# A two-layer language-model tower: bulk weight loads held behind the first two embedding gathers, the pad fill moved and reshaped, and new instruction orders

## The chip, the cores and the metric

The kernel is one launch on one core of a Trainium2 chip. The engines are TensorE (PE, with its weight loads as PEld), VectorE (DVE), ScalarE (ACT), GpSimd (POOL) and SyncE (SP), which issues most transfers. The metric is the device time of one execution in microseconds; lower is better. The time before is the median of three runs.

## The reference, cut to what matters

Four sequences of 512 tokens pass through an embedding and two layers. All arithmetic is fp32.

```python
h = tok(x)                        # three tables, rows gathered by token id, gate softmax, projection
h = h + L0_attn(_layernorm(h))    # 8 heads of 16, kernelised linear attention
h = h + L0_ffn(_layernorm(h))     # weights merged per sequence: W + sum_e g_e * tv_W[e], 8 "task vectors"
h = h + L1_attn(_layernorm(h))    # 8 heads of 64, gated linear attention, causal
h = h + L1_ffn(_layernorm(h))     # top-2 of 8 experts, gelu MLP 128 -> 512 -> 128
# L0_ffn:
W1m = W1 + einsum('be,efd->bfd', g, tv_W1);  W2m = W2 + einsum('be,edf->bdf', g, tv_W2)
# L1_ffn:
dispatch_w, expert_idx = top_k(softmax(xf @ gate_w), 2)
out = sum over e of combine[:, e] * (gelu(xf @ w1[e] + b1[e]) @ w2[e] + b2[e])
```

(The norms' placement is the reference's; the excerpt is shortened.)

## The kernel before

**Work and stages.** `b` is one of four sequences, `T` = 4 tiles of 128 tokens each. The stages have one letter. T is embedding and token projection, A the norm and qkv of layer 0, B its feature maps, C its kv product and output, O its output projection, D the norm before the first MLP, H the merge of the task-vector weights, E the MLP, F the norm and projections of layer 1 (four head pairs), G its causal attention (16 chunks, numbered over all sequences), I the norm and router, R the ranking and the deal of tokens to experts, Z the tables of tiles per expert, X the load of dealt tiles, Q and K the expert tiles (39 of them in two phases: 17 from sequences 0 to 2, 22 with sequence 3's), W the scatter of expert outputs, M the load of these in token order, Y the final sum, U the store. L is the embedding gather of sequences 2 and 3.

**Order.** Every engine runs its list of `ORDER` strictly in turn. An entry `T1.0` is stage T, sequence (or tile, or chunk) 1, phase 0. Dependences between engines are semaphore waits in the sections (`wait(...)`), so an entry whose input is late holds everything behind it on its engine. PSUM banks go round in the order of the PE list (`RING` = 7, `room`).

**The opening.** SP issues the token ids, six small weights (`s_wtok`), five layer-0 weights (`s_w0`, L548), then the twelve loads of `s_w1` (L554): small ones, `tvb2` and `tvb1`, and last the task-vector tables `tv1` and `tv2` of 2 MB each; `tvb2` waits for POOL's zeroing of its tile (`s_const` 2). Then come seven loads of `s_w2` (L557, with `wq`, 1 MB) and seven of `s_w3` (L560). POOL makes `ident`, issues `gather(0)` (four indirect transfers of 128 rows of 900 B, L619), makes `mean`, zeroes `tvb1` and `tvb2`, makes `lnco`, issues `gather(1)`, makes small constants, and then runs its list: `L2.0`, `A0.1`, `L3.0` and so on. The line L1307 is the first operation of T phase 0 on DVE and waits for the sequence's gather. `T0.3` and so on are the transposes and products on PE. `H0.0` on PE is the first user of `s_w1`, `F0.4` the first of `s_w2`.

**The pad fill.** The dealt tokens go to a DRAM tensor `xs` of 16,512 rows of 129 fp32. Before any deal it is filled with ones, since tiles of an expert can hold rows that nobody wrote. POOL fills `lb` with ones in section L of the last sequence (L658, `s_qz`), and SP writes it out with 9 transfers of 128 pieces of 7,396 B (L565, `s_zero`). The fill's end is waited for by the first scan of layer 1 on DVE, because `lb` is its output (F phase 11, `b == 0`), and by the first deal on POOL (`R0.3`).

**The last stages.** `R` phase 3 issues 8 indirect writes per sequence on POOL (L740), `W` one per expert tile on the same queue (L748). `X` on SP waits for the deals of its phase and reads one tile per transfer (L578).

## Time and profile before

| | |
|---|---|
| median of 3 runs | 404.95 us (402.74 to 407.83) |
| the profiled execution | 402.74 us, span 401.1 us |
| mean granted TensorE clock | 0.955 of full |
| PE / PEld busy | 338.9 us (84%) / 257.6 us (64%) |
| DVE / ACT / POOL busy | 290.6 us (72%) / 199.1 us (50%) / 148.5 us (37%) |
| moved by DMA | 33.11 MB in 19,828 packets |

The page cuts the span into 40 slices of 10 us; a digit is the busy share in tenths.

```profile
PE   2670765899699999999999999993999999989980
DVE  1568969779978996699875989899974785332336
PEclk9996689999899999999999999997899999999995
DMA  5997970000000000000001901000012101332155
```

PE is nearly full from slice 11 to slice 38 but for one slice of 3 at 270 us. Before that DVE has the higher digits. The DMA row shows two blocks at the start: loads and gathers to about 33 us, and the pad fill to about 58 us.

### The profile page before, as it was taken

To read this page: it belongs to the slowest core of one execution; us is meant where nothing else is said; L and a number is where in the kernel's file an instruction comes from. 1 tells how busy PE (TensorE), PEld (TensorE's weight loads), DVE (VectorE), ACT (ScalarE), POOL (GpSimd) and SP (SyncE) were. 2 spreads that over 40 slices of the span, in tenths; PEclk is the share of its full clock that TensorE was granted. 3 is DMA by queue.
4 is the path that set the end of the run, shared out by engine and by line. 5 is a ranking of instruction groups with operands and counts; after the bars stand their busy time and mean duration, and the time that the engine had idled before them with its cause. 6 is when DMAs were issued, how large, how long until landed. Compare 5 with 4: busy or idle time off the path is not lost.

```text
span 401.1 us, 8303 instructions
## 1 busy us (share of the span) xinstructions
PE 338.9 (84%) x2525; PEld 257.6 (64%) x2525; DVE 290.6 (72%) x911; ACT 199.1 (50%) x424; POOL 148.5 (37%) x154
## 2 busy tenths in 40 slices
PE   2670765899699999999999999993999999989980
PEld 1330553657544786675976479852489999989970
DVE  1568969779978996699875989899974785332336
ACT  1225639655248269560343702335235875658762
POOL 6836503227220212111321027155420336377771
PEclk9996689999899999999999999997899999999995
DMA  5997970000000000000001901000012101332155
GB/s 130 328 397 253 415 319 1 0 3 0 2 0 2 0 2 2 1 2 0 2 2 57 356 22 42 2 25 28 27 43 61 49 28 51 93 97 76 42 187 157
DMA packets 19828, 33.11 MB, mean 83 GB/s; under 512 B 4779, under 2 KB 13363, under 8 KB 19401
## 3 DMA queue, kind: packets, MB, share of 16 engines
q1 hardware_dynamic: 16744, 26.52, 19.0%
q0 software_dynamic: 3040, 6.06, 4.8%
q8 instruction: 22, 0.36, 0.4%
q14 instruction: 22, 0.17, 0.1%
HBM read 18.78 MB, written 14.24 MB: 82 GB/s over the span
## 4 chain that ended last, share of the span: by engine, by line
PE 59%; DVE 18%; issue 9%; POOL 5%; DMA 4%; ACT 3%; SPq 2%; DVEq 0%; ACTq 0%; POOLq 0%
PE bank L1034 5%; PE bank L1045 5%; PE bank L940 5%; PE bank L969 4%; PE bank L953 4%; PE bank L992 4%; PE bank L985 3%; PE bank L977 3%; PE bank L907 3%; PE bank L887 3%; PE bank L934 3%; PE bank L901 3%; PE bank L925 3%; DMA arena<-in_tables,idx 2%; POOL arena L619 2%
## 5 line engine op out<-in xcount | busy, mean ns | idle before, releaser
L1249 ACT ACTIVATE ht<-bank,arena 128x128 f32<-128x128 f32 x156 | 43.9, 369 | 17.4 <-PE bank L1034 16.0
L740 POOL DMA_INDIRECT dealt<-xy,arena x32 | 31.5, 983 | 39.2 <-issue 24.7
L1045 PE MATMUL bank<-big,ht 128*128 x312 | 39.9, 277 | 0.9 <-ACT ht L1249 0.6
L1045 PEld LDWEIGHTS bank<-big,ht 128*128 128x128 f32 x312 | 37.0, 192 | 2.0 <-issue 1.9
L748 POOL DMA_INDIRECT experts_out<-arena x27 | 27.3, 1012 | 18.9 <-DVE arena L1727 13.1
L940 PE MATMUL bank<-xT_f,wq 128*128 128x512 f32 x64 | 30.4, 631 | 0.0
L1205 ACT ACTIVATE arena<-bank 128x512 f32<-128x512 f32 x12 | 6.8, 595 | 44.4 <-PE bank L961 42.8
L1723 DVE COPY w1s<-big 128x512 f32 x24 | 11.2, 468 | 16.5 <-PE bank L1034 9.9
L940 PEld LDWEIGHTS bank<-xT_f,wq 128*128 128x128 f32 x64 | 12.8, 204 | 15.8 <-issue 14.8
L1505 DVE TENSOR_TENSOR_SCAN lb<-la 128x512 f32<-128x512 f32 x16 | 19.6, 1225 | 2.2 <-ACT la L1191 2.2
L1526 DVE TENSOR_TENSOR arena<-bank,causal 128x512 f32<-128x512 f32 x32 | 20.1, 679 | 0.6 <-PE bank L953 0.6
L1034 PE MATMUL bank<-arena,w1s 128*128 128x128 f32 x136 | 17.8, 276 | 0.8 <-DVE w1s L1723 0.8
L953 PE MATMUL bank<-lb,la 64*128 64x128 f32 x256 | 17.8, 282 | 0.8 <-DVE la L1516 0.8
L781 PE MATMUL bank<-ident,arena 128*128 128x128 f32 x16 | 3.4, 354 | 17.7 <-DVE arena L1332 17.7
L619 POOL DMA_INDIRECT arena<-in_tables,idx x16 | 16.1, 1008 | 5.5 <-issue 4.2
L953 PEld LDWEIGHTS bank<-lb,la 64*128 64x128 f32 x256 | 15.3, 187 | 4.1 <-DVE lb L1512 1.5
L1210 ACT ACTIVATE arena<-bank 128x512 f32<-128x512 f32 x16 | 9.4, 595 | 16.6 <-PE bank L992 14.1
L969 PE MATMUL bank<-arena,vv 128*64 128x128 f32 x256 | 17.3, 278 | 0.0
L1034 PEld LDWEIGHTS bank<-arena,w1s 128*128 128x128 f32 x136 | 16.4, 192 | 1.0 <-DVE arena L1727 1.0
L730 POOL TENSOR_TENSOR arena<-arena 128x8 f32<-128x8 f32 x4 | 6.6, 1658 | 27.9 <-DVE arena L1540 22.9
L992 PE MATMUL bank<-wo,arena 128*128 128x128 f32 x128 | 16.9, 279 | 0.0
L992 PEld LDWEIGHTS bank<-wo,arena 128*128 128x128 f32 x128 | 15.4, 192 | 1.3 <-issue 1.2
(304 smaller groups left out, 884.0 us busy)
## 6 DMA issues: line engine op xcount, KB each, us to landing
dealt<-lb SPq DMA_DIRECT2D x9, 924.5 KB, 10.9
big<-in_tv SPq DMA_DIRECT2D x2, 2048.0 KB
big<-in_ew SPq DMA_DIRECT2D x16, 256.0 KB, 5.7
arena<-dealt SPq DMA_DIRECT2D x27, 64.5 KB, 1.9
wq<-in_wq SPq DMA_DIRECT2D x1, 1024.0 KB, 16.8
vv<-experts_out SPq DMA_DIRECT2D x2, 512.0 KB, 5.4
out<-h SPq DMA_DIRECT2D x3, 256.0 KB, 2.3
b2e<-in_eb SPq DMA_DIRECT2D x1, 512.0 KB
```

Of the source, the lines that this page charges most:

```text
L619: pool.indirect_dma_start(e_in[b][:, t, :], None, a["tables"], bass.IndirectOffsetOnAxis(ap=idx[:, b * T + t:b * T + t + 1], axis=0)).then ...
L740: pool.indirect_dma_start(xs, bass.IndirectOffsetOnAxis(ap=goal[b][:, k, t:t + 1], axis=0), xy[b % 2][:, k, t, :], None).then_inc(s_deal[b ...
L748: pool.indirect_dma_start(yo, bass.IndirectOffsetOnAxis(ap=at[:, D:XW].bitcast(I32), axis=0), at[:, 0:D], None, bounds_check=2 * B * S - 1 ...
L940: did(pe.matmul(p[:], wq[:, at * 512 + j * P:at * 512 + (j + 1) * P], xT_f[:], start=True, stop=True), "F.peq.%s%d" % (name, j), b)
L953: last = pe.matmul(half[m][:, j * P:(j + 1) * P], kk[rows, j, tk], qq[rows, j, tk], start=True, stop=True)
L969: last = pe.matmul(p[m * HD1:(m + 1) * HD1, j * P:(j + 1) * P], vv[:, c, (2 * j + m) * HD1:(2 * j + m + 1) * HD1], sim[k][:, m, j, :], sta ...
L992: last = pe.matmul(p[:, 0:D], oc[k][:, j, :], wo1[:, j, :], start=(j == 0), stop=(j == PAIRS - 1))
L1034: last = pe.matmul(p[:, c * P:(c + 1) * P], w1s[n % WAYS][:, c * P:(c + 1) * P], tiles(g, j, 1)[:, 0, 0:D], start=True, stop=True)
L1045: last = pe.matmul(p[:, 0:D], hid[n % DEEP][:, c * P:(c + 1) * P], big[:, bass.ds(e * FF + (E * FF + c * D), D)], start=(c == 0), stop=(c ...
L1249: last = act.activation(hid[n % DEEP][:, c * P:(c + 1) * P], of("K.up", n)[:, c * P:(c + 1) * P], ACT.Gelu, bias=eb1[:].rearrange("p e c - ...
L1505: did(dve.tensor_tensor_scan(lb[:, j, :], la[:, j, :], la[:, j, :], 0.0, ALU.add, ALU.bypass), "F.dves.sum%d" % j, b)
L1526: did(dve.tensor_tensor(sim[n % 2][:, m], of("G.qk%d" % m, n)[:].rearrange("p (a b) -> p a b", a=PAIRS), causal[:].unsqueeze(1).to_broadca ...
```

## The change

**Loads.** `tvb2`, `tvb1`, `tv1` and `tv2` leave the middle of the `s_w1` group and come last in it, behind a wait for `s_gather[1]` (all four transfers of sequence 1's gather landed) and for `s_const` 4. The `s_w2` and `s_w3` loads follow on the same queue, so they are behind that wait as well.

**POOL's opening.** `mean` and `lnco` are made ahead of the gathers, `gather(1)` follows `gather(0)` directly, and the zeroing of `tvb1` and `tvb2` comes after both. PE's product with `lnco` (L766) waits for `s_const` 2 in place of 4.

**The fill.** The ones are now 387 columns of `w1s[0]`, a tile that the experts' first-weight copy (K phase 0 on DVE) overwrites much later. Five transfers write pieces of 1,548 B, 43 per partition in all; SP waits for the landing of the last sequence's gather ahead of them. DVE's wait for `s_zero` moves from the first scan of F to the first K.

**Orders.** All five lists of `ORDER` are new. No instruction of the lists is added or removed. The passages that the prediction speaks of stand in the diff below.

```diff
-FILL = 9
+FILL = (9, 9, 9, 8, 8)
+FILL_W = 3 * XW
...
     "pool": (
-        "L2.0 A0.1 L3.0 B0.5 A0.3 A1.1 A1.3 O0.1 B1.5 D0.1 A2.1 A2.3 B2.5 A3.1 O1.1 H0.6 A3.3 D0.3 D1.1 E0.5 F0.1 "
...
-        "E3.5 F3.1 I2.1 R1.3 F3.3 R2.3 I3.1 W0.0 W1.0 R3.3 W11.0 W12.0 W7.0 W8.0 W13.0 W14.0 W17.0 W9.0 W3.0 W4.0 "
...
+        "L2.0 A0.1 L3.0 A0.3 B0.5 A1.1 A1.3 O0.1 B1.5 D0.1 A2.1 A2.3 B2.5 H0.6 D0.3 O1.1 D1.1 E0.5 A3.1 A3.3 F0.1 "
...
+        "F3.1 F3.3 R0.3 R1.3 I2.1 R2.3 I3.1 R3.3 W7.0 W0.0 W1.0 W2.0 W8.0 W9.0 W10.0 W11.0 W12.0 W14.0 W13.0 W15.0 "
...
     "pe": (
-        "T0.3 T0.5 T0.7 A0.2 T1.3 T1.5 T1.7 T2.3 A1.2 C0.0 C0.2 T2.5 O0.2 O0.4 T2.7 T3.3 A2.2 C1.0 D0.3 T3.5 H0.0 "
...
-        "F2.37 F2.5 R0.1 E3.3 G6.8 G7.8 G8.2 G8.0 G9.0 G8.5 G9.2 G10.2 G10.0 G8.4 G9.4 G9.5 G11.0 G10.5 I1.3 G10.4 "
-        "I1.5 G8.8 G11.4 G9.8 G10.8 G11.8 F3.3 R1.1 F3.7 F3.5 I2.3 F3.15 I2.5 F3.23 F3.31 R2.1 F3.13 F3.21 F3.29 "
-        "F3.37 G12.0 G13.0 G12.2 G13.2 G14.0 G12.5 G14.2 G12.4 G13.5 G13.4 G15.0 G14.5 G12.8 G14.4 G15.4 G13.8 Q0.0 "
-        "Q1.0 G14.8 K0.1 G15.8 K1.1 K2.1 K3.1 K0.3 K4.1 K5.1 K1.3 I3.3 K2.3 K3.3 I3.5 Q2.0 K4.3 K5.3 K6.1 Q3.0 R3.1 "
...
+        "T0.3 T0.5 T0.7 A0.2 T1.3 T1.5 T1.7 A1.2 C0.0 T2.3 C0.2 T2.5 O0.2 O0.4 T2.7 T3.3 C1.0 A2.2 D0.3 C1.2 H0.0 "
...
+        "F2.29 F2.37 E3.0 E3.1 G8.0 G9.0 E3.3 I1.3 I1.5 G8.2 G9.2 G10.2 G10.0 R0.1 G8.5 G8.4 G9.4 G9.5 F3.3 G10.5 "
+        "F3.7 F3.15 F3.23 G11.0 R1.1 G10.4 G11.4 F3.31 G8.8 G9.8 G10.8 G11.8 F3.5 F3.13 F3.21 F3.29 F3.37 I2.3 I2.5 "
+        "G12.2 G13.2 G14.2 G12.5 R2.1 G12.0 G13.0 G14.0 G15.0 G13.5 G12.4 G13.4 G12.8 G13.8 G14.5 G14.4 G15.4 G14.8 "
+        "G15.8 Q0.0 K0.1 K1.1 K2.1 K0.3 I3.3 Q1.0 K1.3 K2.3 I3.5 K3.1 K4.1 Q2.0 K5.1 K6.1 R3.1 Q3.0 K3.3 K4.3 K5.3 "
...
     "dve": (
-        "T0.0 T0.2 T1.0 T1.2 A0.0 A0.4 T2.0 B0.1 B0.3 B0.5 T2.2 A1.0 B0.7 T3.0 A1.4 C0.1 B1.1 C0.3 B1.3 O0.0 B1.5 "
...
-        "G10.1 I1.2 I1.3 E3.6 G11.1 I1.6 F3.0 I1.8 F3.2 G8.9 G9.9 G10.9 G11.9 R1.0 I2.0 R1.2 F3.9 I2.2 I2.3 F3.6 "
-        "F3.17 I2.6 F3.11 F3.25 I2.8 F3.33 R2.0 F3.19 F3.27 F3.35 R2.2 F3.14 F3.22 F3.30 F3.38 G12.1 G13.1 Z0.0 K0.0 "
...
+        "T0.0 T0.2 T1.0 A0.0 T1.2 T2.0 A0.4 B0.1 B0.3 B0.5 T2.2 B0.7 T3.0 A1.0 A1.4 C0.1 B1.1 B1.3 C0.3 B1.5 O0.0 "
...
+        "G9.1 E3.4 I1.6 E3.6 F3.0 G10.1 F3.2 R0.2 I1.8 R1.0 G11.1 F3.9 F3.17 F3.25 R1.2 F3.11 F3.33 G8.9 F3.19 F3.27 "
+        "G9.9 G10.9 G11.9 F3.35 I2.0 F3.6 F3.14 F3.22 F3.30 I2.2 F3.38 I2.3 I2.6 I2.8 R2.0 R2.2 G12.1 G13.1 G14.1 "
...
         yg = [x.rearrange("p (t k c) -> p t k c", k=2, t=T) for x in (
             qkv[:].rearrange("p t c -> p (t c)")[:, 0:2 * T * D], vv[:].rearrange("p t c -> p (t c)")[:, 0:2 * T * D],
             vv[:].rearrange("p t c -> p (t c)")[:, 2 * T * D:], la[:].rearrange("p a b -> p (a b)")[:, 0:2 * T * D])]
-        ones = lb[:].rearrange("p a b -> p (a b)")
+        ones = w1s[0][:, 0:FILL_W]
 
         big = sb("big", [P, 2 * E * FF])
         tv1 = big[:, 0:E * FF].rearrange("p (i f) -> p i f", i=E)
@@ -547,10 +548,11 @@
                              (bo0, row("bo0", D)), (lngb0, a["lngb0"])):
                 sp.dma_start(dst[:], src).then_inc(s_w0, 16)
             for dst, src in ((g1t, a["g1t"]), (g2r, a["g2r"]), (gcol, a["gcol"]), (w1t, a["w1t"]), (w2t, a["w2t"]),
-                             (tvb2[0:P:J, :], a["tvb2"]), (tvb1[0:P:J, :], a["tvb1"]), (b1t, a["b1t"]),
-                             (b2w, row("b2", D)), (sel, a["sel"]), (tv1, a["tv1"]), (tv2, a["tv2"])):
-                if src is a["tvb2"]:
-                    sp.wait_ge(s_const, 2)
+                             (b1t, a["b1t"]), (b2w, row("b2", D)), (sel, a["sel"])):
+                sp.dma_start(dst[:], src).then_inc(s_w1, 16)
+            sp.wait_ge(s_gather[1], 16 * T)
+            sp.wait_ge(s_const, 4)
+            for dst, src in ((tvb2[0:P:J, :], a["tvb2"]), (tvb1[0:P:J, :], a["tvb1"]), (tv1, a["tv1"]), (tv2, a["tv2"])):
                 sp.dma_start(dst[:], src).then_inc(s_w1, 16)
             for dst, src in ((wq, a["wq"]), (wo1, a["wo1"]), (bq1, a["bq1"]), (bv1, row("bv1", HEADS1 * HD1)),
                              (bo1, row("bo1", D)), (gam, a["gam"]), (causal, a["causal"])):
@@ -559,10 +561,12 @@
                              (b2e, a["eb2"].rearrange("e d -> (e d)").rearrange("(o n) -> o n", o=1).to_broadcast([P, E * D]))):
                 sp.dma_start(dst[:], src).then_inc(s_w3, 16)
 
+            sp.wait_ge(s_gather[B - 1], 16 * T)
             sp.wait_ge(s_qz, 1)
-            part = xs.rearrange("r c -> (r c)").rearrange("(k p j) -> k p j", k=FILL, p=P)
-            for k in range(FILL):
-                sp.dma_start(part[k], ones[:, 0:ROWS * XW // P // FILL]).then_inc(s_zero, 16)
+            part = xs.rearrange("r c -> (r c)").rearrange("(p k j) -> p k j", p=P, j=FILL_W)
+            for i, n in enumerate(FILL):
+                k = sum(FILL[:i])
+                sp.dma_start(part[:, k:k + n, :], ones.unsqueeze(1).to_broadcast([P, n, FILL_W])).then_inc(s_zero, 16)
 
             def section_X(q, ph):
                 f, j, m = BATCHES[q]
@@ -624,18 +628,18 @@
             pool.wait_ge(s_ident, 1)
             pool.affine_select(out=ident[:], in_=ident[:], compare_op=ALU.not_equal, fill=1.0, base=0,
                                pattern=[[-1, P]], channel_multiplier=1).then_inc(s_ident, 1)
-            pool.wait_ge(s_idx, 16)
-            gather(0)
             pool.memset(mean[:], -1.0 / D).then_inc(s_ident, 1)
+            pool.memset(lnco[:], 1.0 - E * LN_MERGE).then_inc(s_const, 1)
             pool.wait_ge(s_ident, 3)
             pool.affine_select(out=mean[:], in_=mean[:], compare_op=ALU.not_equal, fill=1.0 - 1.0 / D, base=0,
                                pattern=[[-1, P]], channel_multiplier=1).then_inc(s_ident, 1)
+            pool.wait_ge(s_const, 1)
+            pool.memset(lnco[0:E, :], LN_MERGE).then_inc(s_const, 1)
+            pool.wait_ge(s_idx, 16)
+            gather(0)
+            gather(1)
             pool.memset(tvb1[:], 0.0).then_inc(s_const, 1)
             pool.memset(tvb2[:], 0.0).then_inc(s_const, 1)
-            pool.memset(lnco[:], 1.0 - E * LN_MERGE).then_inc(s_const, 1)
-            pool.wait_ge(s_const, 3)
-            pool.memset(lnco[0:E, :], LN_MERGE).then_inc(s_const, 1)
-            gather(1)
             pool.memset(blk[:], 1.0 / S).then_inc(s_const, 1)
             pool.memset(mhalf[:], -0.5).then_inc(s_const, 1)
             pool.memset(half_pi[:], HALF_PI).then_inc(s_const, 1)
@@ -732,7 +736,7 @@
             def section_R(b, ph):
                 if ph == 3:
                     if b == 0:
-                        pool.wait_ge(s_zero, 16 * FILL)
+                        pool.wait_ge(s_zero, 16 * len(FILL))
                     wait(pool, "R.dve.pi", b)
                     wait(pool, "I.dvei.id", b)
                     for t in range(T):
@@ -762,7 +766,7 @@
             pe.wait_ge(s_ident, 2)
 
             pe.wait_ge(s_wtok, 16 * 6)
-            pe.wait_ge(s_const, 4)
+            pe.wait_ge(s_const, 2)
             pe.matmul(bank[6][:, 0:2 * D], lnco[:], lnr[:], start=True, stop=True).then_inc(s_lnw, 1)
 
             pe.wait_ge(s_ident, 4)
@@ -1498,8 +1502,6 @@
                         wait(dve, "F.acte.e%d" % j, b)
                         did(dve.tensor_scalar(la[:, j, :], la[:, j, :], 1e10, None, ALU.min), "F.dvee.e%d" % j, b)
                     if step == 4:
-                        if b == 0:
-                            dve.wait_ge(s_zero, 16 * FILL)
                         wait(dve, "G.pe2.av", (b - 1) * T + 3)
                         wait(dve, "F.actl.l%d" % j, b)
                         did(dve.tensor_tensor_scan(lb[:, j, :], la[:, j, :], la[:, j, :], 0.0, ALU.add, ALU.bypass),
@@ -1713,6 +1715,7 @@
                 if ph == 0:
                     if n == 0:
                         dve.wait_ge(s_w3, 16 * 7)
+                        dve.wait_ge(s_zero, 16 * len(FILL))
                     for k in range(E if n == 0 else 0):
                         dve.wait_ge(s_ew[k], 32)
                     wait(dve, "Z%d.dve.ei" % (2 * g), 0)
```

## Rows read from the trace of the kernel before

**Rows 1.** Windows: busy us (count) of PE, PEld, DVE, ACT, POOL; PEclk, DMA, GB/s

```profile
120.00:258.00 138.00, 138.00 (x1105) 97.28 (x1103) 116.18 (x340) 64.92 (x115) 30.15 (x26) 1.00 0.10 36
...
258.00:290.00 32.00, 24.46 (x103) 13.76 (x102) 29.84 (x104) 12.08 (x20) 15.45 (x16) 0.89 0.08 26
...
338.00:353.00 15.00, 13.52 (x115) 12.80 (x114) 5.68 (x16) 9.89 (x34) 6.85 (x8) 1.00 0.30 80
...
353.00:390.00 37.00, 36.27 (x320) 35.81 (x319) 11.57 (x34) 24.69 (x82) 28.46 (x29) 1.00 0.35 106
```

**Rows 2.** Timeline of the opening: start us, us, engine line op out<-in [idle before <-releaser]

```profile
2.85 1.13 POOL L619 DMA_INDIRECT arena<-in_tables,idx  x1 [1.33 <-DMA idx<-in_idx]
...
9.57 0.97 POOL L619 DMA_INDIRECT arena<-in_tables,idx  x1 [0.16 <-issue]
...
11.46 1.09 DVE L1307 TENSOR_TENSOR arena<-arena,la 128x900 f32<-128x900 f32 x1
...
11.84 0.91 SPq L554 DMA_DIRECT2D big<-in_tv  x2
...
13.67 0.95 POOL L619 DMA_INDIRECT arena<-in_tables,idx  x1 [0.30 <-issue]
...
17.24 0.96 POOL L619 DMA_INDIRECT arena<-in_tables,idx  x1 [0.15 <-issue]
...
21.01 0.95 POOL L619 DMA_INDIRECT arena<-in_tables,idx  x1 [0.30 <-issue]
...
21.95 0.63 PE L797 MATMUL bank<-ident,xT_a 128*128 128x128 f32 x4 [0.78 <-ACT xT_a L1086]
...
22.01 1.10 DVE L1307 TENSOR_TENSOR arena<-arena,la 128x900 f32<-128x900 f32 x1 [5.64 <-DMA arena<-in_tables,idx]
...
25.13 0.17 DVE L1324 TENSOR_REDUCE arena<-arena 128x4 f32<-128x12 f32 x1 [0.28 <-ACT arena L1075]
...
26.77 0.87 DVE L1279 BATCH_NORM_STATS2 arena<-h 128x6 f32<-128x128 f32 x4
...
27.95 0.17 DVE L1285 TENSOR_SCALAR arena<-arena 128x4 f32<-128x4 f32 x1
...
29.29 2.19 DVE L1345 SCALAR_TENSOR_TENSOR qkv<-bank,arena,bqkv 128x384 f32<-128x384 f32 x4 [1.17 <-POOL arena L665]
...
31.40 1.09 DVE L1307 TENSOR_TENSOR arena<-arena,la 128x900 f32<-128x900 f32 x1
...
31.52 1.06 ACT L1097 ACTIVATE sq<-qkv 128x1024 f32<-128x1024 f32 x1 [2.77 <-DVE qkv L1345]
...
34.15 1.21 DVE L1352 TENSOR_REDUCE arena<-sq 128x64 f32<-128x1024 f32 x1
```

**Rows 3.** Listing of L619, landing: gathers issued near 9.6, 12.1, 21.0, 33.6 us

```profile
DMA to landing us min/median/max: 3.5/3.5/3.5
...
DMA to landing us min/median/max: 8.3/8.3/8.3
...
DMA to landing us min/median/max: 7.9/7.9/7.9
...
DMA to landing us min/median/max: 3.2/3.2/3.2
```

**Rows 4.** Listing of L557 (seven loads from `wq` on), landing

```profile
DMA to landing us min/median/max: 15.3/16.2/16.8
```

**Rows 5.** Timeline: seq 0's normaliser and seq 1's `u` product on VectorE

```profile
56.15 0.26 ACT L1102 ACTIVATE arena<-arena 128x64 f32<-128x64 f32 x1
...
56.75 0.17 DVE L1394 TENSOR_SCALAR arena<-bank 128x16 f32<-128x16 f32 x1 [0.66 <-PE bank L838]
...
59.45 1.21 DVE L1358 TENSOR_TENSOR u<-qkv,arena 128x1024 f32<-128x1024 f32 x1
```

**Rows 6.** Timeline: the last sequence's layer-1 projections

```profile
273.06 0.17 DVE L1567 TENSOR_REDUCE arena<-arena 128x4 f32<-128x32 f32 x1
...
276.93 0.43 DVE L1499 TENSOR_SCALAR la<-la 128x512 f32<-128x512 f32 x1
...
277.61 0.61 PE L1015 MATMUL bank<-arena 128*128 128x32 f32 x2 [6.35 <-DVE arena L1595]
...
282.22 0.75 DVE L1604 TENSOR_TENSOR arena<-arena,bank 128x8 f32<-128x8 f32 x4
...
284.06 0.75 DVE L1512 SCALAR_TENSOR_TENSOR lb<-bank,arena,lb 128x512 f32<-128x512 f32 x1
```

**Rows 7.** Groups of PE in 258 to 290 us; then the page's section 5

```profile
L940 PE MATMUL bank<-xT_f,wq 128*128 128x512 f32 x16 | 9.3, 748 | 0.0
...
L940 PE MATMUL bank<-xT_f,wq 128*128 128x512 f32 x64 | 30.4, 631 | 0.0
```

**Rows 8.** Waits of PE in 290 to 400 us: total, times, longest

```profile
PE bank L1024 <- DMA arena<-dealt: 1.2, 1, 1.2
```

**Rows 9.** Section 6 of the page: issues, count, KB each, median us to landing

```profile
dealt<-lb SPq DMA_DIRECT2D x9, 924.5 KB, 10.9
```

More of the change, by code:

```diff
@@ L133 @@
     "sp": (
-        "V5.0 V2.0 V6.0 V4.0 V1.0 V3.0 V0.0 V7.0 X0.0 X1.0 X2.0 X4.0 X3.0 X5.0 X6.0 X7.0 X8.0 X9.0 X10.0 M0.0 M1.0 "
-        "M2.0 U0.0 M3.0 M3.1 U1.0 U2.0 U3.0 U3.1"),
+        "V0.0 V7.0 V6.0 V2.0 V4.0 V3.0 V5.0 V1.0 X0.0 X1.0 X4.0 X2.0 X3.0 X5.0 X6.0 X7.0 X8.0 X9.0 X10.0 M0.0 M1.0 "
+        "M2.0 M3.0 M3.1 U0.0 U1.0 U2.0 U3.0 U3.1"),
     "pool": (
[20 rows of a table removed]
-    "act": (
[11 rows of a table removed]
-    "dve": (
[15 rows of a table removed]
[20 rows of a table added]
+    "act": (
[11 rows of a table added]
+    "dve": (
[15 rows of a table added]
 }
```

70 rows, old and new, of the table ORDER are left out of this document.

## The prediction

> **What bounds the kernel now.** I read the page's digits first, then busy time by windows, the timeline of the opening with the landing times of the gathers, and last the waits of PE in the windows where it isn't full.
>
> The windows say that from 120 to 258 us PE is busy for all 138 us at the full granted clock, and that it is nearly full again from 353 to 390 us [rows 1]. A new order can't shorten such a stretch, since the count of products is unchanged; it can only open holes in it. What there is to win lies in three places.
>
> First, the opening, to about 107 us, where DVE carries more than PE and its list is served in turn. DVE waits 5.64 us, to 22.01, for the gather of sequence 1 [rows 2]. Second, 258 to 290 us: PE is busy 24.46 of 32 us, at a mean clock of 0.89, while DVE is busy 29.84 of 32. There DVE is the bound [rows 1]. Third, 338 to 353 us: PE is busy 13.52 of 15 us [rows 1], and one product waits 1.2 us for a dealt tile [rows 8].
>
> **The opening.** Gathers of 900-byte rows that are issued before the bulk loads get going land 3.5 us after their issue. One issued near 12.1, just after the task-vector tables at 11.84, takes 8.3 us, and one near 21.0 takes 7.9 us; near 33.6, with the loads over, it is 3.2 us [rows 2, 3]. So the bulk loads cost a gather 4 to 5 us, and the change takes them from sequence 1's.
>
> Step 1. The eight transfers of the first two gathers now go out in a row from 2.85. Seven steps of 1.26 us (17.24 to 21.01 is three of them) put the last at 11.7; I take 12.0, where before it was 13.67 [rows 2]. It lands 3.5 us later, at 15.5. T0.0 starts when the first gather has landed: its last transfer goes out near 6.7 and lands 3.5 to 4 us later, so at about 10.5, which is 1 us ahead of 11.46. T1.0 therefore starts at about 15.5 in place of 22.01: 6.5 us.
>
> Step 2. This doesn't reach the next stage whole. A0.0 needs `h` of sequence 0. PE's transposes for it start at 21.95 and last 0.63 us [rows 2]; 1 us earlier and with 0.6 us for ScalarE's copy, `h` is there at 22.2. ScalarE's new list has this copy ahead of sequence 1's exponential. A0.0 takes 1.35 us (26.77 to 27.95 plus 0.17) and T1.2 1.64 us (25.13 to 26.77) [rows 2], so DVE is ready for T2.0 at 25.2.
>
> Step 3. T2.0 needs sequence 2's gather. POOL has the same constants between the gathers as from 13.67 to 17.24, 3.6 us, and two memsets more. The 3.6 us hold ten such small operations, so I put 0.7 us for two. The gather then goes out from 12.0 + 3.6 + 0.7 = 16.3 to 20.1. The bulk loads start when sequence 1's gather lands, at 15.5, so this gather now travels in their company from its first or second transfer on: 7.9 us, the row of the gather at 21.0 [rows 3]. It lands at 28.0. DVE's new list has T2.0 ahead of A0.4, so A0.4 waits with it; this is what is queued behind the late transfer, and ScalarE's B0.0 waits for A0.4.
>
> Step 4. T2.0 to the next operation is 2.75 us (31.40 to 34.15), A0.4 is 2.19 us and ScalarE's square 1.06 us [rows 2]: 28.0 + 2.75 + 2.19 + 1.06 = 34.0. Before, B0.1 started at 34.15. The wait that is taken away from sequence 1 comes back at sequence 2, and the term is **−0.1 us**. Its bounds: if that gather lands by 25.2, the term is −2.9; if it queues behind all bulk loads like the loads from `wq` on, 16.2 us [rows 4], it lands at 36.3 and the term is +8.2. I stay with 7.9 us, the row of the same instruction in the same company.
>
> By the Trainium skill, DMA: Bandwidth & Descriptors, Queues, rings and completion order, each DMA engine takes turns between the queues that have work, a packet at a time. By that rule a gather never stands behind the whole bulk queue, so the last bound falls away and the sum stays as it is; 7.9 us beside 16.2 us in one stretch of the trace agrees.
>
> Step 5, to 107 us. In the new DVE list B1.3 goes ahead of C0.3. Before, B1.3 (L1358) started at 59.45, behind C0.3's wait and work from 56.75, though ScalarE's inputs for it began at 56.15 [rows 5]. The most is 59.45 − 56.75 = 2.7 us; part comes back, since C0.3 now waits instead and the output projection hangs on it. I take **−1.0 us**, between −2.7 and 0. POOL's A0.3 and PE's A1.2 and T2.3 also change places; A1.4 still follows the end of A1.0 and its power operation, so nothing is put for them.
>
> **The loads and the fill.** The loads held back are first used by H0.0 and F0.4 beyond 70 us; the digits show the whole block over by 33 us, and a delay of 15.5 − 11.84 = 3.7 us leaves over 30 us of cover: 0. The fill has 8.3 MB (nine times 924.5 KB) [rows 9]. It now starts after the last gather, at about the same time, and has five times as many pieces. Its first user is the first deal, beyond 230 us. It would have to run nine times longer than its 22 us to be late: 0. What it costs beside other work is unchanged. Taking DVE's wait for it out of F costs and gains nothing, as the digits show it over at 58 us. The smaller fill of ones shortens POOL's opening; that is off the path.
>
> **The last projections (258 to 290 us).** In the old lists PE has R2.1 ahead of F3.13, the first of four pairs of q and k projections. R2.1 waits for the router of sequence 2 on DVE and starts at 277.61 after 6.35 us of idle [rows 6]. The 16 products behind it then run at 748 ns; all 64 of this line take 30.4 us, so the other 48 take (30.4 − 9.3) / 48 = 0.44 us each, and the low level of the clock (1.2 in place of 2.4 GHz for part of it) costs 9.3 − 16 × 0.44 = 2.3 us [rows 7]. In the new lists R2.1 stands after all projections, and the router's DVE work (I2.6, I2.8, R2.0, R2.2) after the last of F's. DVE decides, so I count its work: 273.06 to 276.93 is 3.9 us of router between two F operations, R2.2 is 284.06 − 282.22 = 1.8 us [rows 6]; 5.7 us leave. R0.2, of the same form as R2.2, comes in ahead of F3.9: +1.8. Sum **−3.9 us**; bounds 0 (DVE's new list is as long as the old on the path) and −8.7 (6.35 + 2.3, all of PE's loss). What left is covered by the attention's stretch that follows, where PE has G12 to G15 in hand.
>
> **The end.** POOL's list has the last deal R3.3 ahead of all scatters, and on PE R3.1 has three K.3 entries ahead of it fewer. The tiles of phase two come earlier by up to that. PE's loss from 338 to 353 is 1.5 us [rows 1], of which 1.2 us is the wait for the tile [rows 8]. I take **−1.0 us**, bounds 0 and −1.5. After PE's last product there is the same chain of scatter, load, sum and store: 0.
>
> **Sum.** −0.1 − 1.0 − 3.9 − 1.0 = −6.0 us. Against the profiled execution of 402.74 us this is 396.7; it is the lowest of the three runs. Against the median, 404.95 − 6.0 = 399.0 us.
>
> **Rivals.**
>
> A. *The opening passes through.* Sequence 2's gather lands by 25.2: 2.8 us more, 396.2. For it: the loads start only as it is issued, and its first transfer may escape them. Against it: the transfer issued 0.3 us behind the tables took 8.3 us [rows 3]. 13%.
>
> B. *The new orders give back what they win.* From 120 to 258 us PE has no idle time to lose, and every entry of its list has moved. One product placed ahead of a late input holds the rest, as R2.1 did for 6.35 us. One such hole about the size of the F term leaves 399.0 + 4.0 = 403.0. For it: DVE is busy 116.18 of 138 us there, a margin of 16%. 24%.
>
> C. *The gather queues behind the bulk.* With 16.2 us to land [rows 4], T2.0 starts at 36.3, and the total is 399.0 + 8.3 = 407.3, slower than before. It decides from a landing time of about 14 us on (7.9 + 6.0). 8%.
>
> D. *The orders fit better than I can read.* All of PE's loss in the F stretch goes (−4.8 more) and B1.3 gives 2.7: 399.0 − 4.8 − 1.7 = 392.5. 12%.
>
> The forecast has the remaining 43%, its own range 396 to 402.
>
> **How the numbers follow.** The range of 391 to 407 leaves out the far end of D and the half of C beyond it, and holes larger than B's. Faster by over 2% is below 396.85: D, most of A and a part of the forecast's low side, 12 + 9 + 13 = 34%. Slower by over 2% is above 413.05: two holes of B's kind together with C, or one of over 14 us, 7%. The rest, 59%, is within 2%, which is about what a measurement of this kernel can tell from no change.
>
> **What would show it.** Step 1: L1307's second instance at about 15.5, with little wait. Steps 3 and 4: its third with a wait of about 3 us for the gather, and L1352's first at about 34. The F stretch: no wait of PE for L1595 above 1 us, and the 16 products of L940 at 0.44 us. The end: no wait of L1024 for `dealt`. I am wrong if L1352 starts before 32 or after 37, if PE shows holes between 115 and 250, or if DVE is full in the F stretch for as long as before.

## The result and the profile after

| | before | after |
|---|---|---|
| median | 403.34 us (401.65 to 407.97, 12 runs) | 415.67 us (412.79 to 416.9, 12 runs) |
| profiled span | 401.1 us | 414.9 us |
| mean granted TensorE clock | 0.955 | 0.938 |

The ratio is 1.030, 95% interval 1.027 to 1.034: slower by 3%, where 399.0 us and a range up to 407 had been forecast. Ratios, here and below, leave out executions more than 1.5% above the fastest of their kernel and medians don't, so for a kernel of few executions the two can differ.

The first reading is the busy line of the two pages. Before it is PE 338.9 us in 2525 products (the table ahead of the prediction); after:

```profile
PE 348.9 (84%) x2525; PEld 266.2 (64%) x2525; DVE 286.8 (69%) x911; ACT 199.8 (48%) x424; POOL 147.9 (36%) x154
```

The same products are busy 10.0 us longer, and PE's idle time (span less busy) goes from 62.2 to 66.0 us. So of 13.8 us in the span 10.0 are longer busy time and 3.8 are holes. The trace lists when the clock stood at its half level: PE was busy there for about 34 us, before for about 16. If a product takes twice as long at half level, half of that difference, 9 us, is the clock's (an estimate; the last section has what supports it). Behind 100 us the clock fell three times, at 107.1, 291.5 and 318.8, each time beside or just behind waits of PE: 3.4 us up to 107.9, 1.7 and 1.0 us up to 291.3, 2.5 and 0.8 us up to 318.7.

The windows of the kernel after (busy us of PE, PEld, DVE, ACT, POOL; clock; DMA), the first and fourth added to those of [rows 1]:

```profile
107.00:120.00 13.00, 10.42 (x39) 8.51 (x40) 9.36 (x42) 2.16 (x6) 2.06 (x2) 0.51 0.00 1
120.00:258.00 138.00, 135.19 (x1005) 91.43 (x1003) 114.29 (x329) 66.62 (x113) 25.04 (x20) 1.00 0.09 32
258.00:290.00 32.00, 29.94 (x222) 19.83 (x221) 27.92 (x95) 14.04 (x25) 20.68 (x19) 1.00 0.11 34
290.00:338.00 48.00, 42.84 (x396) 39.35 (x394) 29.33 (x138) 21.70 (x49) 11.62 (x12) 0.89 0.14 38
338.00:353.00 15.00, 14.71 (x127) 14.20 (x126) 10.57 (x32) 10.12 (x35) 9.27 (x10) 1.00 0.19 55
```

The stretch of the last projections, 258 to 290, is what the prediction wanted: PE 29.94 us at full clock in place of 24.46 at 0.89 [rows 1]. The loss lies ahead of it (107 to 120 at clock 0.51) and behind it (290 to 338 with 5.2 us idle, at 0.89). From 120 to 258 PE has 2.8 us of holes where it had none.

The opening after, on the timeline (columns as in [rows 2]), and the landing times of the third gather's four transfers:

```profile
15.92 1.08 DVE L1311 TENSOR_TENSOR arena<-arena,la 128x900 f32<-128x900 f32 x1
...
16.26 1.58 POOL L623 DMA_INDIRECT arena<-in_tables,idx  x1 [0.16 <-issue]
...
20.66 0.95 POOL L623 DMA_INDIRECT arena<-in_tables,idx  x1 [0.30 <-issue]
...
23.84 0.87 DVE L1283 BATCH_NORM_STATS2 arena<-h 128x6 f32<-128x128 f32 x4 [5.07 <-ACT h L1093]
...
30.49 1.10 DVE L1311 TENSOR_TENSOR arena<-arena,la 128x900 f32<-128x900 f32 x1 [3.68 <-DMA arena<-in_tables,idx]
...
32.74 1.37 DVE L1316 TENSOR_TENSOR arena<-arena 128x12 f32<-128x12 f32 x1
...
32.80 1.27 POOL L676 TENSOR_TENSOR h<-h,bo 128x512 f32<-128x512 f32 x1
...
34.44 2.19 DVE L1349 SCALAR_TENSOR_TENSOR qkv<-bank,arena,bqkv 128x384 f32<-128x384 f32 x4
...
36.66 1.06 ACT L1101 ACTIVATE sq<-qkv 128x1024 f32<-128x1024 f32 x1 [7.95 <-DVE qkv L1349]
...
37.75 1.22 DVE L1356 TENSOR_REDUCE arena<-sq 128x64 f32<-128x1024 f32 x1 [1.13 <-ACT sq L1101]
```

```profile
DMA to landing us min/median/max: 8.0/8.6/9.8
```

T1.0 is at 15.92, near the 15.5 of the forecast. But T2.0 waits to 30.49, and A0.4 (L1349), which the old lists had at 29.29 [rows 2], stands behind it at 34.44; sequence 0's B0.1 (L1356) is at 37.75 in place of 34.15.

PE's waits from 285 to 325 us (total, times, longest):

```profile
PE bank L1028 <- DMA arena<-dealt: 2.5, 1, 2.5
PE bank L1004 <- DVE xy L1551: 1.9, 2, 1.7
PE bank L1010 <- ACT xT_i L1227: 1.0, 1, 1.0
PE bank L1038 <- DVE h L1533: 0.8, 1, 0.8
```

### The profile page after: what moved, and what is told of

Its sections match the earlier page's. It is cut to its first block, busy times and chain, and to the rows that moved or that the text cites. A ratio compares the mean times of both kernels' runs of the same rounds, so it can differ in the third digit from the quotient of the medians.

```text
span 414.9 us, 8298 instructions
## 1 busy us (share of the span) xinstructions
PE 348.9 (84%) x2525; PEld 266.2 (64%) x2525; DVE 286.8 (69%) x911; ACT 199.8 (48%) x424; POOL 147.9 (36%) x154
## 4 chain that ended last, share of the span: by engine, by line
PE 57%; DVE 13%; ACT 8%; issue 7%; SPq 5%; DMA 4%; POOL 4%; DVEq 1%; POOLq 0%; ACTq 0%
PE bank L944 6%; PE bank L1049 5%; PE bank L1038 4%; PE bank L957 4%; PE bank L891 3%; PE bank L938 3%; PE bank L905 3%; PE bank L973 3%; PE bank L989 3%; POOL arena L623 3%; PE bank L911 3%; PE bank L981 2%; SPq L581 2%; DMA arena<-in_tables,idx 2%; SPq L582 2%
## 5 line engine op out<-in xcount | busy, mean ns | idle before, releaser
L744 POOL DMA_INDIRECT dealt<-xy,arena x32 | 32.5, 1014 | 37.2 <-DVE arena L1621 26.7
L944 PE MATMUL bank<-xT_f,wq 128*128 128x512 f32 x64 | 28.7, 594 | 0.2 <-DVE vv L1498 0.2
L944 PEld LDWEIGHTS bank<-xT_f,wq 128*128 128x128 f32 x64 | 11.9, 190 | 14.1 <-issue 12.4
L1726 DVE COPY w1s<-big 128x512 f32 x24 | 10.6, 442 | 14.7 <-PE bank L1038 9.4
L715 POOL TENSOR_TENSOR arena<-arena 128x4 f32<-128x4 f32 x4 | 4.2, 1044 | 46.0 <-DVE arena L1289 46.0
L1038 PE MATMUL bank<-arena,w1s 128*128 128x128 f32 x136 | 18.8, 293 | 0.8 <-DVE h L1533 0.8
L1730 DVE TENSOR_TENSOR arena<-bank,b2e 128x128 f32<-128x128 f32 x27 | 7.5, 288 | 17.0 <-PE bank L1049 17.0
L623 POOL DMA_INDIRECT arena<-in_tables,idx x16 | 17.5, 1094 | 4.9 <-issue 4.3
L1190 ACT ACTIVATE la<-bank,arena 128x512 f32<-128x512 f32 x16 | 10.7, 688 | 17.1 <-PE bank L938 13.9
L1218 ACT ACTIVATE arena<-bank 128x512 f32<-128x512 f32 x12 | 7.2, 598 | 23.9 <-PE bank L973 13.0
L1038 PEld LDWEIGHTS bank<-arena,w1s 128*128 128x128 f32 x136 | 17.7, 208 | 1.2 <-DVE h L1533 1.0
L1283 DVE BATCH_NORM_STATS2 arena<-h 128x6 f32<-128x128 f32 x64 | 13.9, 280 | 5.2 <-ACT h L1093 5.1
```

The source lines that it names most:

```text
L623: pool.indirect_dma_start(e_in[b][:, t, :], None, a["tables"], bass.IndirectOffsetOnAxis(ap=idx[:, b * T + t:b * T + t + 1], axis=0)).then ...
L744: pool.indirect_dma_start(xs, bass.IndirectOffsetOnAxis(ap=goal[b][:, k, t:t + 1], axis=0), xy[b % 2][:, k, t, :], None).then_inc(s_deal[b ...
L944: did(pe.matmul(p[:], wq[:, at * 512 + j * P:at * 512 + (j + 1) * P], xT_f[:], start=True, stop=True), "F.peq.%s%d" % (name, j), b)
L1038: last = pe.matmul(p[:, c * P:(c + 1) * P], w1s[n % WAYS][:, c * P:(c + 1) * P], tiles(g, j, 1)[:, 0, 0:D], start=True, stop=True)
```

## Experiments

"Code" is everything in the change but the order tables: held loads, the opening of POOL's program, the new fill. "Lists" are the tables. Times are medians of 4 to 12 executions, ratios are against the kernel before on the same chip. The last table of this section has four marks, the span and PE's busy time for every kernel; these come from one profiled execution each.

### Lists or code

Four kernels: new lists alone; code alone (old lists); of the code the held loads and POOL's opening alone; the fill alone.

```diff
 x1_orders: before, ORDER = new tables
 x2_code:   after,  ORDER = old tables
 x3_loads:  before + (wait s_gather[1], s_const 4 ahead of tvb2, tvb1, tv1, tv2; POOL's opening)
 x4_fill:   before + (FILL = (9, 9, 9, 8, 8), ones = w1s[0], wait s_gather[B - 1], s_zero waited for at the first tile)
```

> The kernel before with the new order tables alone; loads, first gathers and fill as before. Theory O, the new lists cost most of the 12.3 us (entries of PE's list stand ahead of late inputs, as in rival B): 410 to 416 us, with PE idle ahead of L821-like entries early and ahead of R2.1 near 290. Theory L, the held loads, the moved gathers and the fill cost it, and the lists alone are worth what the prediction put: 399 to 403 us. Should both carry about half, 407 to 410 us. This list expects T2.0 early, and the third gather is as before (issued near 17.2 to 21), so T2.0 ahead of A0.4 should hold B0.1 until about 35.

> The changed kernel with the old order tables: loads held until sequence 1's gather, POOL's opening and the fill as changed. Theory O: 401 to 405 us, about the kernel before, since A0.4 stands ahead of T2.0 and the late third gather holds less. Theory L: 410 to 416 us. If the fill alone costs, the loss shows from 40 to 75 us, where it travels.

> The kernel before with only the loads held and POOL's opening reordered; old order tables, old fill with its waits. Theory O: 399 to 403 us: T1.0 at 15.9 in place of 22.0, the third gather lands near 30.5, A0.4 goes ahead of T2.0 by the old list, so B0.1 starts at about 30 to 33 in place of 34.15. Theory L: 406 to 412 us, with B0.1 later than 34.15.

> The kernel before with only the fill changed: pieces of 1,548 bytes from the weight copy's space, started after the last gather, and DVE's wait for it moved out of F to the first tile. The trace of the changed kernel shows it at about 250 GB/s over some 33 us where the old one ran at about 410 GB/s over 20 us. By the prediction (cost of the fill unchanged): 402 to 404 us, the same as before. If the fill's longer stretch slows PE, DVE or the last gather: 405 to 410 us, with longer operations between 38 and 75 us.

Measured: new lists alone 410.71 us, ratio 1.017 (1.008 to 1.026); code alone 402.72, 0.999 (0.994 to 1.003); loads alone 403.80, 0.997 (0.992 to 1.002); fill alone 403.34, 0.997 (0.992 to 1.001). The fill of the last moved 265 and 169 GB/s in 34 to 54 and 54 to 74 us, where that of before moved 363 and 81, and cost nothing measurable. So neither loads nor fill cost or gain anything that can be told, theory O holds. Where "old lists" are named below, the kernel with the code alone is meant. There is an interaction: the lists cost 7 us with the old code and 13 with the new. With old lists and new code the opening reads:

```profile
25.44 2.19 DVE L1349 SCALAR_TENSOR_TENSOR qkv<-bank,arena,bqkv 128x384 f32<-128x384 f32 x4 [1.17 <-POOL arena L669]
...
30.23 1.10 DVE L1311 TENSOR_TENSOR arena<-arena,la 128x900 f32<-128x900 f32 x1 [2.60 <-DMA arena<-in_tables,idx]
...
32.99 1.22 DVE L1356 TENSOR_REDUCE arena<-sq 128x64 f32<-128x1024 f32 x1
```

The third gather is as late here (30.23), but A0.4 is done in its shadow.

### The opening: one entry, one gather

Two edits of the kernel after, each alone, and two kernels that take the new lists only up to D1 (about 110 us; PE through D1.3, DVE through D1.2, ACT through D1.4), without and with the first edit.

```diff
 y1_swap (DVE):    -T1.2 T2.0 A0.4 B0.1        +T1.2 A0.4 T2.0 B0.1
 v3_gather2 (POOL): gather(1)
                   +gather(2)
                    pool.memset(tvb1[:], 0.0)
                    (L2.0 then issues nothing)
 y2_early:     new lists to D1, old ones from there
 z4_swapearly: the same with y1_swap's edit
```

> The changed kernel with one entry of DVE's list moved: A0.4 ahead of T2.0, as in the old list. Theory S, T2.0 ahead of A0.4 carries the early third gather's lateness into sequence 0: B0.1 goes from 37.75 back to about 33, and since the new lists alone took 410.7 where all together took 415.7, the time falls by about 5 us, to 410 to 411. Rival, the time lost early is caught up by waits further on: 414 to 416 us.

> The changed kernel, new lists, with one edit: the third gather goes out right behind the second, ahead of POOL's constants and so ahead of the bulk loads. The disputed size is its landing: 9.8 us in the changed kernel, 7.9 in the prediction, 3.5 for one in empty queues. Theory S (T2.0's wait is the opening's loss): it lands near 19 to 20, T2.0 starts at 26 to 27 without a wait for it, B0.1 at 33 to 34 in place of 37.75, and the time is 410 to 412, as with A0.4 moved ahead. Rival, the bulk loads and constants, now 4 us later, hold sequence 0 as much as the gather did: 414 to 417.

> The changed kernel with the new lists only up to D1 (about 110 to 120 us), old lists from there. The rest of the trace is then the old one moved by what is lost before: the shift at sequence 0's first q projection was 8.7 us in the changed kernel. Theory E, the early stretch is the larger part: 403 + 8 = 410 to 412 us, with the half clock from 110 to 120. Theory M, the loss is made in the middle and the end: 403 to 406 us.

> The changed kernel with the new lists only up to D1, as in the run that took 409.7, but with A0.4 ahead of T2.0 on DVE as in the old list; old lists from D1 on. Theory S (the early part's loss is T2.0 ahead of A0.4): 403 to 405 us. Rival, the other moved entries before D1 (B1.3 ahead of C0.3, A1.2 ahead of T2.3 and so on) lose as much: 407 to 410 us.

Measured: A0.4 first 410.56 us, ratio 1.011 (1.000 to 1.022); the early gather 408.54, 1.011 (1.007 to 1.015), against 1.030 for the change; new lists to D1 409.69, 1.018 (1.012 to 1.023); those with A0.4 first 405.44, 1.006 (1.003 to 1.008). Three pairs say the same: the late gather with T2.0 ahead of A0.4 costs 4 to 7 us (415.67 against 410.56 and 408.54, 409.69 against 405.44), and undoing either half of it takes that away. The first of the three is the weakest: its four executions lie between 404.5 and 411.7 us. The timeline of the kernel with the early gather, and its landing times:

```profile
26.33 1.09 DVE L1313 TENSOR_TENSOR arena<-arena,la 128x900 f32<-128x900 f32 x1
...
29.07 2.19 DVE L1351 SCALAR_TENSOR_TENSOR qkv<-bank,arena,bqkv 128x384 f32<-128x384 f32 x4
...
32.39 1.22 DVE L1358 TENSOR_REDUCE arena<-sq 128x64 f32<-128x1024 f32 x1 [1.13 <-ACT sq L1103]
```

```profile
DMA to landing us min/median/max: 2.7/2.7/3.0
```

These are five transfers, the second gather's last with the third's four. Three microseconds to land in place of 8 to 9.8, for the same four transfers issued 3.3 to 4.0 us earlier, ahead of the bulk loads. The shift of 5.4 us at B0.1 stays within 0.2 us at every mark of the table up to sequence 3's router, so nothing behind catches it up.

### The middle, the router and the end

Old lists everywhere but in one stretch, all with the new code. "Middle" is D1 to the end of sequence 3's projections; `z3_mid` stops ahead of those projections (DVE from R1.0, PE from F3.3, ACT from F3.4 old again), which puts sequence 2's router back. "Late" is from G12.0 on, cut again at about tile 6 (PE through R3.1 and K5.3).

```diff
 y3_middle: old to D1 | new to F3.38, R2 | old
 z3_mid:    old to D1 | new to F3.0/F3.2 | old
 y4_late:   old to F3.38, R2             | new
 w4_c_f:    old to F3.38, R2 | new to K5 | old
 w1_tiles:  old to K5                    | new
```

> The changed kernel with the old lists up to D1, the new ones from there to the end of sequence 3's projections (R2.1 right behind them), old ones after. Theory E: within 2 us of the old lists' 402.7, no hole from 120 to 250. The prediction's step for the F stretch alone would give 398.8. Theory M, sequence 2's router now comes 13 to 19 us later and with it the first dealt tiles, so PE runs out of attention work and waits for a dealt tile near 310: 405 to 409 us.

> The changed kernel with old lists up to D1 and again from sequence 3's first projection entries on (DVE from R1.0, PE from F3.3); new lists only between, about 120 to 250 us. The whole middle in new order took 411.5 where old lists took 402.7. Theory R, the loss of the middle is the late router of sequence 2, which this run puts back: 401 to 405 us, no wait of PE for a dealt tile above 1.5 us. Rival, the loss is made by the order of 120 to 250 us itself: 408 to 412 us.

> The changed kernel with the old lists up to the end of sequence 3's projections, new ones from there. By the prediction's step for the end: 401.7 us, 1 us less than the old lists' 402.7. If the loss of some 3 us after 290 us belongs to the new order of the tiles alone and not to late input: 405 to 407 us.

> The changed kernel with the old lists up to about tile 6 (PE through R3.1 and K5.3), the new ones from there, so that the last deal R3.3 goes ahead of all scatters and the second phase's tiles come as in the new lists. New lists from G12 on had taken 410.0 where old ones took 402.7. By the prediction's step for the end: 401.7 us. Theory T, what is lost is the order between G12 and tile 5, where the new lists put every tile behind all attention products and PE waited 1.8 us for a dealt tile and 0.8 us for its weights with nothing else to do: 401 to 404 us here, and 408 to 410 in the complement. Rival, the order of the later tiles: 408 to 410 us here.

> The complement: old lists up to the end of sequence 3's projections, new ones from G12 to tile 5, old ones after. Theory T: 408 to 410 us, PE idle some 5 us more than with the old lists between 285 and 325. Rival: 402 to 404 us.

Measured: middle 411.52 us, ratio 1.022 (1.017 to 1.027); without the projections 409.84, 1.014 (1.009 to 1.018); late 409.98, 1.019 (1.010 to 1.028); its first part 409.94, 1.014 (1.005 to 1.023); its second part 407.27, 1.007 (1.002 to 1.012). Middle and late lie above both ranges that had been given for them, the second part between its two; the run without the projections came out in its rival's range, and the first part in theory T's.

The middle. With the whole middle new, sequence 2's first deal (L744) went out at 291.72, which is 2.3 us behind the last sequence's first score product; with old lists it went out at 283.74, 3.2 us ahead of that product. PE waited from 285 to 325 us for:

```profile
PE bank L1028 <- DMA arena<-dealt: 3.6, 1, 3.6
PE bank L1019 <- DVE arena L1597: 3.6, 1, 3.6
```

With the router put back the deal is again 2.7 us ahead of that product, and the one wait left there is 1.1 us for `la`, in two. By the marks, from F0 to G12 the late router saves 174.75 − 171.98 = 2.8 us, and from G12 to I3 it loses 35.12 − 29.28 = 5.8 us. That is the forecast's gain, and more than its return. Theory R is right about this wait, but its number is missed: putting the router back left 409.84 us, so most of the middle's loss isn't the router's. What stayed is PE's waits from 115 to 258 us, products placed just ahead of their inputs (of the kernel with the router put back):

```profile
PE bank L1010 <- ACT xT_i L1227: 1.0, 1, 1.0
PE bank L989 <- ACT arena L1218: 0.8, 1, 0.8
PE bank L996 <- ACT arena L1214: 0.6, 1, 0.6
PE bank L989 <- DVE vv L1498: 0.5, 1, 0.5
PE bank L973 <- DVE arena L1528: 0.4, 1, 0.4
PE bank L944 <- DVE vv L1498: 0.2, 1, 0.2
```

Six waits, 3.5 us. With the old lists PE is busy for all 138 us from 120 to 258. The rest of this kernel's loss is 3.5 us by F0, read in the last section.

The end. Theory T and its rival are both half right: either part alone costs. PE's waits from 285 to 325 us in the kernel with the first part alone, then the window of the same stretch in it, then in the kernel with old lists:

```profile
PE bank L1028 <- DMA arena<-dealt: 2.6, 2, 1.8
PE bank L965 <- DVE la L1518: 1.7, 1, 1.7
PE bank L1004 <- DVE xy L1551: 1.0, 1, 1.0
PE bank L1038 <- DVE h L1533: 0.8, 1, 0.8
```

```profile
285.00:325.00 40.00, 33.95 (x344) 29.05 (x343) 25.65 (x96) 16.79 (x36) 11.30 (x11) 1.00 0.16 43
```

```profile
285.00:325.00 40.00, 38.94 (x395) 34.56 (x394) 27.24 (x106) 20.23 (x47) 10.43 (x10) 1.00 0.17 47
```

PE idles 6.1 us in place of 1.1. The old list has Q0.0, Q1.0 and K0.1 between the last attention products; the new one has them after G15.8, so the tile's load and its weights' copy have no product beside them. The second part's span is 4.1 us longer than the old lists', and its PE is busy 4.7 us longer. The trace has two waits for dealt tiles, 1.0 us up to 342.0 and 1.3 us up to 346.3, where the old lists have one of 1.2 us up to 352.2, and the clock at half level from 343.2 to 350.0, where theirs is full; from 325 to 360 us it is 0.90 in place of 1.00. Which of the moved entries makes the second wait wasn't tested. In spans, the new lists to D1 cost 406.2 − 400.2 = 6.0 us, the middle and the late part, each counted from F0 on, 7.3 and 6.9. That is 20.2, and all new lists together cost 14.7 (414.9 − 400.2), so the losses don't add.

### F's wait on PE alone, and B0.1

```diff
 z1_r21 (PE, old lists):  -F3.31 R2.1 F3.13 F3.21 F3.29   +F3.31 F3.13 F3.21 R2.1 F3.29
 v1_b01 (DVE, old lists): -T2.0 B0.1                      +B0.1 T2.0
```

> The changed kernel with the old lists, and of the F stretch one edit: R2.1 on PE goes two q and k projections back, behind F3.21. This is the prediction's F term without its other half (DVE keeps its order and the router stays early). If PE's 6.35 us wait before R2.1 and the 2.3 us of half clock behind it are on the path: 396 to 399 us. If DVE decides there, which is full for the stretch: 401 to 403 us, PE's wait only moves.

> The changed kernel with the old lists, and B0.1 moved ahead of T2.0 on DVE. With old lists DVE ended A0.4 at about 27.7 and waited to 30.23 for the third gather, and B0.1 stood behind T2.0 at 32.99 though its input from ScalarE follows A0.4 by about 1.1 us. Theory D (DVE is the bound to 107 us, so what it waits is lost): B0.1 at about 29, the time 400 to 401, 2 us less. Rival, T2's own chain is as urgent: 402 to 404.

Measured: 402.66 us, ratio 0.993 (0.989 to 0.997), and 403.05, 0.998 (0.995 to 1.000), beside 402.72 for the same lists without the edit. PE's waits from 255 to 292 us with R2.1 moved:

```profile
PE bank L944 <- DVE lb L1514: 4.0, 1, 4.0
PE bank L1019 <- DVE arena L1597: 2.9, 1, 2.9
```

6.9 us in place of 6.4: the wait is cut in two and not shortened. DVE decides there, and the time is in that rival's range.

B0.1's move put it at 30.50, 2.5 us sooner, but F0 starts at 115.59 in place of 115.91, and the time is the rival's too. T2.0 had moved the other way, to 31.64 from 30.23. So B0.1 alone doesn't tell what the opening loses; T2.0 has to be read with it.

### The version that the runs point to

```diff
 w2_old_g2: after, old lists, gather(2) right behind gather(1)
 w3_best:   the same, R2.1 behind F3.21
```

> The changed kernel with the old lists and the third gather right behind the second. The same edit took 7 us off with the new lists (415.7 to 408.5), where T2.0 stood ahead of A0.4. Here A0.4 goes first anyway and T2.0's wait for the gather was about 2.5 us, from 27.7 to 30.2. If DVE's wait is on the path: B0.1 near 30.5 in place of 32.99 and 400 to 401 us. If not (B0.1 ahead of T2.0 brought nothing that could be measured): 402 to 403 us.

> The changed kernel with the old lists, the third gather right behind the second, and R2.1 behind F3.21 on PE. R2.1's move alone took 402.7 us against 404.0 (ratio 0.9933). Theory: the two gains add, 398 to 401 us, ratio 0.985 to 0.993. Rival, DVE is the bound of the F stretch and the opening's gain is not kept: 402 to 404 us.

Measured: 400.30 us, ratio 0.990 (0.982 to 0.998), and 400.97, 0.993 (0.989 to 0.998). Both lie below the kernel before, by about 1%, and well below the changed one. Against the code alone, 0.999 (0.994 to 1.003), neither interval is clear of its neighbour, so a gain of the early gather with old lists is likely but not shown. No sum of the two gains can be seen. PE waited 4.0 us for `lb` in the second, as with R2.1 moved before. B0.1 came at 31.02, 2.0 us sooner than with old lists and a late gather.

Starts in us of: DVE's B0.1, PE's first q product of F0 (L938), the last sequence's first score product (L957), I3's transposes (L1004); then the span and PE's busy time.

| kernel | B0.1 | F0 | G12 | I3 | span | PE busy |
|---|---|---|---|---|---|---|
| before | 34.15 | 116.75 | 287.70 | 316.44 | 401.1 | 338.9 |
| code alone | 32.99 | 115.91 | 286.98 | 315.77 | 400.2 | 338.9 |
| loads alone | 33.57 | 118.48 | 289.70 | 318.19 | 403.3 | 342.7 |
| fill alone | 33.58 | 118.04 | 289.29 | 317.89 | 402.0 | 342.9 |
| lists alone | 34.80 | 119.98 | 292.58 | 319.00 | 409.1 | 346.2 |
| after | 37.75 | 125.40 | 297.98 | 324.40 | 414.9 | 348.9 |
| after, early gather | 32.39 | 120.15 | 292.73 | 319.19 | 408.6 | 347.6 |
| after, A0.4 first | 33.07 | 120.30 | 293.03 | 319.24 | 409.9 | 347.7 |
| new to D1 | 35.80 | 121.89 | 293.35 | 321.75 | 406.2 | 342.9 |
| the same, A0.4 first | 33.05 | 117.72 | 288.49 | 317.55 | 401.5 | 338.1 |
| middle | 32.94 | 117.42 | 289.40 | 324.52 | 409.0 | 342.7 |
| middle to F3 | 33.03 | 119.40 | 294.15 | 323.43 | 408.1 | 344.5 |
| late | 33.04 | 117.84 | 293.23 | 317.90 | 409.0 | 344.1 |
| late, first part | 32.85 | 117.09 | 292.48 | 317.16 | 409.3 | 341.7 |
| late, second part | 33.17 | 115.61 | 286.62 | 315.47 | 404.3 | 343.6 |
| R2.1 moved | 32.35 | 119.54 | 291.52 | 319.48 | 403.4 | 345.2 |
| B0.1 first | 30.50 | 115.59 | 286.54 | 315.45 | 398.9 | 339.0 |
| old lists, early gather | 31.02 | 113.48 | 284.48 | 313.34 | 398.1 | 338.5 |
| the same, R2.1 moved | 31.29 | 118.60 | 290.59 | 318.54 | 403.2 | 345.6 |

## Why the prediction was wrong

**Three terms of the sum failed, and a fourth was never in it.** The opening, put at −0.1, and the end, put at −1.0, were losses; the F term of −3.9 was won in part and lost again behind it; and the lower clock behind new holes, about 9 us of PE's busy time, was priced only where it was to go away. The new code with the old lists takes 402.7 us, like the kernel before, so all of this belongs to the lists, alone or with the late gather.

- Step 1 was right: T1.0 at 15.92 (forecast 15.5).
- Step 2 was 1.6 us short: A0.0 at 23.84 where 22.2 was forecast. T0.0 came 0.35 us sooner (11.11), not 1, and PE's product L796 for it took 1.91 us where the same product (L792) took 1.02 before; why isn't shown.
- Step 3 failed in size. The gather was issued when forecast (16.26 to 20.66), but landed in up to 9.8 us, not 7.9, and T2.0 came at 30.49, not 28.0.
- Step 4 failed twice over. POOL's A0.3, put down at nothing, ran beside T2.0's L1316, which took 1.37 us; A0.4 started 1.2 us later for it (34.44, where 30.49 + 2.75 is 33.24). The Trainium skill, SBUF — State Buffer, section "SBUF: two separate sides", says that VectorE, in an operation with two SBUF inputs against a GpSimd one that reads SBUF, and GpSimd share one port pair as an exclusive lock, held for a whole instruction; the trace agrees in that L1316 ends at 34.11 and POOL's operation at 34.07, though it has L1316 start 0.06 us ahead of the other. It is a matter of when the two meet: with the new lists to D1, which have the same entries, POOL's operation started at 30.60 beside the reduction L1314, which took its usual 1.09 us, and L1316 took 0.17. And the wait was treated as exchanged for the old one, while the old list held A0.4 in its shadow. The term was −0.1; B0.1 came 3.6 us later than before, 4.8 later than with the old lists and the same code. The condition for being wrong, L1356 after 37, was met.
- Step 5's gain of 1.0 didn't show: new lists to D1 with A0.4 first still took 405.4 us, 2.7 more than old lists, and reach F0 1.8 us later. B1.3 ahead of C0.3 wasn't tested alone.
- The loads and the fill at 0: right by themselves, both also measured alone. With the new lists the code's late third gather is half of the loss.
- The F stretch: what was said of it happened. PE's wait for L1597 is gone, the 16 products of L944 took 7.0 us as worked out, in place of 9.3:

```profile
L944 PE MATMUL bank<-xT_f,wq 128*128 128x512 f32 x16 | 7.0, 592 | 0.0
```

  The failing sentence is "What left is covered by the attention's stretch that follows". Sequence 2's router releases its deals, and these the first tiles. A term of −3.9 measured −2.8, then +5.8, with and without the router's move.
- The end at −1.0 failed: the new order from G12 on cost 7.3 us by itself (medians, 409.98 against 402.72). The wait for a dealt tile at 352.9 that was to vanish is still 1.0 us (at 375.6), and a new one of 2.5 us opened at 317.4.
- The middle, put at nothing, where one hole of some 4 us was rival B: the kernel after has 2.8 us of small holes from 120 to 258 us, the one with the router put back 3.5 us in six. Rival B was nearest in mechanism, but several places carry it and none was priced with the clock.

Rival C, the only one that ended slower, had the right transfer and a wrong price: it needed 14 us of landing to decide. At 9.8 us the entry behind it decided.

## What to carry to other kernels

A wait costs what stands behind it in the same list, so a moved late input is priced by the entry that the old list had in its shadow. Work that is taken off a bound engine's path (here the router) must be followed to the transfer and the tile that it releases. And order tables should be compared with their own code held fixed, since about half of this loss came from the two together.
